# The last batch's second-layer attention output formed turned, with a diagonal of inverse sums, in a graph-attention block

**Trace summary.** How to read it: one execution, slowest core, us unless ns; L and a number is a source line. 1 busy time by engine, 2 the same in 40 slices (tenths; PEclk the granted TensorE clock), 3 DMA queues, 4 the chain that set the end, 5 groups by cost and what they waited for, 6 DMA issues and landing times.

```text
span 144.2 us, 3279 instructions; the slowest of 8 cores (143.6 to 144.2 us)
## 1 busy us (share of the span) xinstructions
PE 137.5 (95%) x1004; PEld 128.3 (89%) x1004; DVE 123.7 (86%) x412; ACT 110.7 (77%) x262; POOL 57.1 (40%) x58
## 2 busy tenths in 40 slices
PE   6999899999999999999999999999999999999970
PEld 2478788999999999999999999999999999987850
DVE  1557999899999999998999489899967999859973
ACT  4373898999999999969898996999987780267410
POOL 2303999507377500186704134521290060520512
PEclk9999999999999999999999999999999999999999
DMA  5799995000000000000000000000010000001122
GB/s 97 177 233 283 283 274 80 2 0 0 5 2 0 0 5 0 2 0 0 7 0 0 0 7 0 0 2 5 16 59 0 5 0 0 0 0 33 44 73 75
DMA packets 6723, 6.38 MB, mean 44 GB/s; under 512 B 817, under 2 KB 6578, under 8 KB 6706
## 3 DMA queue, kind: packets, MB, share of 16 engines
q1 hardware_dynamic: 6706, 6.17, 16.4%
HBM read 5.12 MB, written 1.05 MB: 43 GB/s over the span
## 4 chain that ended last, share of the span: by engine, by line
PE 82%; DMA 4%; ACT 3%; SPq 3%; issue 2%; DVE 2%; POOL 1%; POOLq 1%; ACTq 0%
PE bank L472 46%; PE bank L639 16%; PE bank L490 9%; PE bank L481 6%; DMA x_all<-in_x_dram 4%; PE bank L598 3%; PE bank L528 1%; SPq L254 1%; DVE st L1339 1%; ACT p_all L1006 1%; POOL rs L350 1%; ACT hs L946 1%; PE bank L497 1%; SPq L248 1%; POOLq L34 1%
## 5 line engine op out<-in xcount | busy, mean ns | idle before, releaser
L1006 ACT ACTIVATE p_all<-z_all,negm 128x256 f32<-128x256 f32 x40 | 20.0, 506 | 0.2 <-DVE negm L1466 0.2
L995 ACT ACTIVATE z_all<-z_all,f 128x256 f32<-128x256 f32 x40 | 17.9, 508 | 1.1 <-DVE m L1456 0.9
L1456 DVE CUSTOM_DVE_ANT_0 z_all<-bank,mask 128x256 f32<-128x256 f32 x40 | 14.5, 420 | 2.9 <-PE bank L598 1.9
L390 POOL TENSOR_TENSOR p_all<-p_all,rinv 128x512 f32<-128x512 f32 x7 | 7.2, 1041 | 18.4 <-DVE rinv L1482 18.4
L472 PE MATMUL bank<-pt_hi,wh_hi 128*128 128x256 f32 x64 | 13.6, 293 | 0.0
L639 PE MATMUL bank<-wo_hi,ht_hi 128*128 128x258 f32 x64 | 13.3, 289 | 0.0
L1291 DVE TENSOR_TENSOR pt_lo<-bank,pt_hi 128x512 fp32r<-128x512 f32 x17 | 11.5, 685 | 2.0 <-ACT pt_hi L1022 2.0
L1022 ACT ACTIVATE pt_hi<-bank 128x512 fp32r<-128x512 f32 x17 | 9.9, 593 | 4.1 <-PE bank L490 4.1
L639 PE MATMUL bank<-wo_lo,ht_hi 128*128 128x258 f32 x64 | 12.9, 283 | 0.0
L472 PE MATMUL bank<-pt_hi,wh_lo 128*128 128x256 f32 x64 | 12.7, 279 | 0.0
L1040 ACT ACTIVATE p_all<-bank,minus_one 128x512 f32<-128x512 f32 x16 | 10.9, 685 | 1.8 <-PE bank L472 1.7
(11 more groups left out here) (177 smaller groups left out, 409.8 us busy)
## 6 DMA issues: line engine op xcount, KB each, us to landing
z_all<-in_L_gnn_W_heads_dram SPq DMA_DIRECT2D x4, 256.0 KB, 7.9
hh_all<-in_L_gnn_W_out_dram SPq DMA_DIRECT2D x1, 1024.0 KB, 8.7
x_all<-in_x_dram SPq DMA_DIRECT2D x3, 256.0 KB, 7.6
out_dram<-x_all SPq DMA_DIRECT2D x3, 256.0 KB, 2.9
wij<-in_L_gnn_W_t_dram SPq DMA_DIRECT2D x2, 256.0 KB, 4.6
w_f<-in_L_gnn_w_dram SPq DMA_DIRECT2D x2, 256.0 KB, 6.4
x_all<-in_x_dram SPq DMA_DIRECT2D x2, 128.0 KB, 2.9
p_all<-in_adj_t_dram SPq DMA_DIRECT2D x2, 128.0 KB, 3.3
```

The source lines that it names most:

```text
L995: nc.scalar.activation(z[h][:, i, :], z[h][:, i, :], ACT.Prelu, bias=f1, alpha=SLOPE).then_inc(leaky_ready[h], 1)
L1006: last = nc.scalar.activation(p[h][:, i, :], z[h][:, i, :], ACT.Exp, bias=m, accum_out=rsum[h][:, b, i, :])
L1456: last = nc.vector.tensor_tensor_reduce(z[h][:, i, :], tiles(BANK_ROWS[k][b])[:, h % 2, :], mask[:, i, :], 1.0, -3e38, ALU.add, ALU.max, m ...
```

**Timings so far.**

| | us |
|---|---|
| time, median of 3 runs | 146.38 (146.20 to 146.58) |
| profiled execution | 146.05 |
| its span, slowest of 8 cores (core 0) | 144.2 |
| spans of the 8 cores | 143.6 to 144.2 |
| busy: TensorE, VectorE, ScalarE, GpSimd | 137.5, 123.7, 110.7, 57.1 |
| share of TensorE in the chain that ended last | 82% |

**Computes.**

```python
h = relu(layernorm(x))
x = x + deg * (h @ Wi.T + b) + adj @ (h @ Wj.T)          # 256 nodes, 256 features
h = relu(layernorm(x))
# four attention heads, then one second-layer head over their concatenation
def gat(x, W, a):
    Wh = x @ W;  e = leaky(Wh @ a[:O] + (Wh @ a[O:]).T);  e = where(adj > 0, e, -1e9)
    return softmax(e, axis=-1) @ Wh
h = concat([elu(gat(h, W_heads[k], a_heads[k])) for k in range(4)])
out = elu(gat(h, W_out, a_out))
y = relu(out @ w1 + b1) @ w2 + b2 + out
x = x + layernorm(y) * gamma + beta
```

**Change tried.** For the last batch's two units, `turn_p` no longer transposes: it multiplies the probabilities with a diagonal matrix of the inverse sums, which VectorE makes in `inverse`, so that the result is transposed and normalised at once. `head_out` swaps its operands and gives the output turned (features on partitions); `elu_exp` and `elu_last` then need no scale, and `elu_last` writes straight into the operand of `ffn_hidden`. `turn_out`, `out_high` and `out_plus_b2` of units 3 and 4 go. `add_residual` multiplies the turned output with the identity, and a new `add_bias` brings b2 into the same bank. The rest is orders: every engine's list of stages and the assignment of PSUM banks are new, some stages change engine (the adjacency's conversion from VectorE to ScalarE, `hidden(2)` likewise, some normalisations), and the four filler products ahead of `features(2, 0)` go. The diff is cut to its core; the reordering of the lists is shown only in extracts.

```diff
--- before.py
+++ after.py
+        diag = sb("diag", [P, NT, P])
...
+        TURNED_UNITS = range(BATCHES - 1, BATCHES - 1 + NT)
+
+        def diagonal_made(u):
+
+            return TURNED_UNITS[0] + 2 * (u - TURNED_UNITS[0] + 1)
...
+                if h == LAST and u in TURNED_UNITS:
+                    pe.wait_ge(rinv_ready[h], diagonal_made(u))
+                    _, ts, _, n = unit(u)
+                    for j in range(NT):
+                        last = nc.tensor.matmul(tiles(BANK_PT[h][u])[:, j, n], p[h][:, ts[0], j * P:(j + 1) * P], diag[:, ts[0], :],
+                                                start=(j == 0), stop=(j == NT - 1))
+                    last.then_inc(pt_psum[h], 1)
...
+                if h == LAST and u in TURNED_UNITS:
+                    i = ts[0]
+                    outs = [(tiles(BANK_PV[h][u])[:, i, c * P:(c + 1) * P], c == 0,
+                             [(w2h_w[:, j, c * P:(c + 1) * P], pt_w[:, j, i * P:(i + 1) * P]) for j in range(NT)]) for c in range(DT)]
+                    whole_products(outs).then_inc(pv_psum[h], 1)
+                    return
...
-                pe.wait_ge(ot_hi, u + 1)
+                if u in TURNED_UNITS:
+                    pe.wait_ge(hh_ready[LAST], u + 1)
+                else:
+                    pe.wait_ge(ot_hi, u + 1)
...
+            def add_bias(u):
+
+                pe.wait_ge(late_in, LATE_IN)
+                nc.tensor.matmul(tiles(BANK_Y[u])[:, unit(u)[1][0], :], ones_row[:, :], b2_r[0:1, :], start=True, stop=False)
+
             def add_residual(u):
 
                 ts = unit(u)[1]
                 pe.wait_ge(constants, CONST_IDENT)
+                if u in TURNED_UNITS:
+                    i = ts[0]
+                    pe.wait_ge(hh_ready[LAST], u + 1)
+                    for c in range(DT):
+                        nc.tensor.matmul(tiles(BANK_Y[u])[:, i, c * P:(c + 1) * P], ot_w[:, c, i * P:(i + 1) * P], ident[:, :],
+                                         start=False, stop=False)
+                    return
                 pe.wait_ge(ob2_ready, u + 1)
...
+            pe.wait_ge(columns1_ready, 2)
             turn_h1(2)
-            pe.wait_ge(columns1_ready, 1)
-            warm_up(2, 4)
-            warm_up(2, 4)
-            pe.wait_ge(columns1_ready, 3)
-            features(2, 0)
+            pe.wait_ge(x1_ready, 2)
...
+            add_bias(3)
+            pe.wait_ge(y_ready, 2)
             ffn_hidden(2)
-            pe.wait_ge(y_ready, 2)
+            pe.wait_ge(ex_ready[4], 3)
             turn_p(4, 3)
-            pe.wait_ge(ex_ready[4], 3)
+            pe.wait_ge(z_ready[2], 5)
+            add_bias(4)
             turn_p(4, 4)
             head_out(4, 3)
             head_out(4, 4)
             ffn_output(2)
-            pe.wait_ge(f_full, 3)
-            turn_out(3)
-            pe.wait_ge(z_ready[2], 5)
-            turn_out(4)
             ffn_hidden(3)
             ffn_hidden(4)
             add_residual(3)
@@ -1033,9 +1061,12 @@
                 b, ts, _, _ = unit_of(h, u)
...
-                    act.wait_ge(rinv_ready[h], u + 1)
+                    turned = u in TURNED_UNITS
+                    if not turned:
+                        act.wait_ge(rinv_ready[h], u + 1)
                     for i in ts:
-                        last = nc.scalar.activation(p[h][:, i, :], tiles(BANK_PV[h][u])[:, i, :], ACT.Exp, scale=rinv[h][:, b, i, :])
+                        last = nc.scalar.activation(p[h][:, i, :], tiles(BANK_PV[h][u])[:, i, :], ACT.Exp,
+                                                    scale=1.0 if turned else rinv[h][:, b, i, :])
                 else:
...
+            adjacency_full(0)
             affine_1(0, 0)
+            adjacency_full(1)
             affine_1(0, 1)
             setup_degrees()
...
-            features2_high(3)
             out_high(2)
             leaky(4, 3)
             leaky(4, 4)
             probs(4, 3)
             probs(4, 4)
+            features2_high(3)
             pt_high(4, 3)
+            hidden(2)
             pt_high(4, 4)
             hidden_high(2)
             elu_exp(4, 3)
             elu_exp(4, 4)
-            out_high(3)
-            out_high(4)
             hidden(3)
             hidden(4)
...
-                b, _, t, _ = unit_of(h, u)
+                b, ts, t, _ = unit_of(h, u)
                 dve.wait_ge(p_ready[h], u + 1)
+                if h == LAST and u in TURNED_UNITS:
+                    dve.wait_ge(constants, CONST_IDENT)
+                    nc.vector.reciprocal(rinv[h][:, b, t], rsum[h][:, b, t]).then_inc(rinv_ready[h], 1)
+                    dve.wait_ge(rinv_ready[h], diagonal_made(u) - 1)
+                    nc.vector.tensor_scalar(diag[:, ts[0], :], ident[:, :], rinv[h][:, b, ts[0], :], None, ALU.mult).then_inc(rinv_ready[h], 1)
+                    return
                 nc.vector.reciprocal(rinv[h][:, b, t], rsum[h][:, b, t]).then_inc(rinv_ready[h], 1)
...
+                if u in TURNED_UNITS:
+                    i, n = ts[0], unit(u)[3]
+                    nc.vector.scalar_tensor_tensor(out=ot_w[:, :, n], in0=tiles(BANK_PV[LAST][u])[:, i, :].rearrange("p (c n) -> p c n", c=DT),
+                                                   scalar=1.0, in1=p[LAST][:, i, :].rearrange("p (c n) -> p c n", c=DT),
+                                                   op0=ALU.mult, op1=ALU.max).then_inc(hh_ready[LAST], 1)
+                    return
...
+            inverse(4, 3)
+            inverse(4, 4)
             times_gamma(1)
-            inverse(4, 3)
-            hidden(2)
             output(1)
+            elu_clip(3)
             hidden_low(2)
-            inverse(4, 4)
-            elu_clip(3)
             elu_last(3)
             elu_clip(4)
             elu_last(4)
```

More of the change, by code:

```diff
@@ L122, in gnn_block_kernel @@
         BANK_BIAS = 3
[L123 to L136, removed]
+        BANK_SPREAD = [2, 5, 6, 1]
+        BANK_H1T = [0, 4, 5, 3]
+        BANK_AH = [1, 3, 4, 2]
+        BANK_X1 = [4, 7, 5, 4]
+        BANK_H2T = [0, 4, 1, 0]
+        BANK_L2 = [2, 6, 4, 6]
+        BANK_OT = [2, 7, 1, 0, 0]
+        BANK_FF = [0, 2, 4, 1, 5]
+        BANK_Y = [6, 4, 3, 2, 0]
+        BANK_WH = [[0, 6, 4, 2], [6, 4, 2, 0], [2, 4, 4, 2]]
+        BANK_ROWS = [[2, 2, 0, 1], [3, 3, 6, 4], [7, 3, 2, 0]]
+        BANK_PT = [[3, 7, 1, 3, 0], [0, 1, 1, 6, 0], [2, 1, 4, 0, 0], [0, 0, 5, 1, 0], [0, 5, 1, 5, 1]]
+        BANK_PV = [[0, 6, 5, 7, 0], [1, 0, 0, 6, 0], [2, 1, 1, 2, 0], [3, 7, 4, 3, 0], [1, 7, 5, 6, 7]]
+        HEAD_ORDER = [[1, 3, 2, 0], [3, 1, 2, 0], [1, 2, 3, 0], [0, 3, 2, 1]]
         def tiles(k):
@@ L411, in _ @@
             rstd_1(1)
+            wij_low(0)
             rstd_1(2)
@@ L414, in _ @@
             rstd_1(3)
-            wij_low(0)
             rstd_2(0)
@@ L420, in _ @@
             wij_low(1)
+            x_plus_bias(2)
+            rstd_2(1)
             rstd_1(4)
-            rstd_2(1)
             h1_low(3)
-            x_plus_bias(2)
+            x1_plus_beta(0)
             x_plus_bias(3)
@@ L427, in _ @@
             wo_low(0)
+            normalise(3, 0)
             wo_low(1)
             rstd_2(2)
-            x1_plus_beta(0)
             rstd_2(3)
-            normalise(0, 1)
+            normalise(1, 1)
+            normalise(3, 1)
             normalise(2, 1)
-            normalise(3, 1)
             x1_plus_beta(1)
+            w1_low()
             pt_low(2, 1)
             x1_plus_beta(2)
-            w1_low()
+            w2_low()
             normalise(0, 2)
-            w2_low()
             ht_low(2, 1)
@@ L444, in _ @@
             x1_plus_beta(3)
-            hidden_low(0)
             rstd_3(0)
-            normalise(3, 3)
             ht_low(0, 2)
             out_plus_b2(1)
+            normalise(0, 3)
             hidden_low(1)
             pt_low(4, 2)
+            out_plus_b2(2)
             rstd_3(1)
-            out_plus_b2(2)
-            out_plus_b2(3)
-            out_plus_b2(4)
             rstd_3(2)
@@ L687, in _ @@
             gathered(0)
+            pe.wait_ge(degrees, 2)
             turn_h1(0)
+            spread_a(0)
             spread_bias()
-            spread_a(0)
             own_products(0)
@@ L693, in _ @@
             spread_a(1)
+            pe.wait_ge(deg_b_ready, 2)
+            gathered(1)
+            pe.wait_ge(x1_ready, 1)
+            turn_h1(1)
             spread_a(2)
-            pe.wait_ge(degrees, 2)
-            turn_h1(1)
-            gathered(1)
             own_products(1)
+            neighbour_products(1)
+            turn_h2(0)
             spread_a(3)
-            neighbour_products(1)
-            pe.wait_ge(deg_b_ready, 2)
             gathered(2)
-            turn_h2(0)
-            pe.wait_ge(x1_ready, 1)
+            pe.wait_ge(columns1_ready, 1)
+            features(2, 0)
+            pe.wait_ge(columns1_ready, 2)
             turn_h1(2)
-            pe.wait_ge(columns1_ready, 1)
-            warm_up(2, 4)
-            warm_up(2, 4)
```

(224 more changed lines are left out.)

**Predicted.** The prediction took TensorE to set the end in the tail. Tail +0.13 us, middle nothing and start -0.6 summed to about -0.5 us, so 145.9 us, with a range of 145.1 to 146.9.

**Effect.** The kernel needs nearly the same time, 0.49% less.

The changed kernel takes 145.73 us (median of 6 runs, 145.54 to 145.88) against 146.44 us for the kernel before in the same session (146.20 to 146.70). The ratio is 0.9951, with a 95% interval of 0.9938 to 0.9965: faster by 0.49%, or 0.71 us. The span of the slowest core in the profiled execution went from 144.2 to 143.7 us.

What follows compares the result with a forecast made beforehand.

Steps and rivals of the forecast that it cites:

- its largest term: Start, ahead of the first features: two thirds of the 0.86 us of filler products on the path go, -0.6 us.
- The tail: Behind the last batch's second-layer probabilities: chain gets shorter, TensorE's work longer, and they cancel at +0.13 us.
- the bias rows: Tail: two new bias rows on TensorE, priced as whole products of 256 columns at 0.49 us each, +0.98 us.
- the four products with a diagonal: Tail: they replace the four transposes of the probabilities, 4 x (0.25 - 0.115) = +0.54 us.
- four transposes: Tail: the four transposes of the output go, at 0.115 us each, -0.46 us.
- the stop of 0.55 us: Tail: TensorE's stop between the end of the second pair and the hidden products goes with its eviction, -0.55 us.
- the stop of 0.38 us: Tail: TensorE's pause between the previous unit's hidden products and the second transposes is filled by new work, -0.38 us.
- The conversion moved to ScalarE: Start: new orders move the adjacency conversion off VectorE ahead of the first features' operands; supports the -0.6 us.
- The middle: Between start and tail: filled with TensorE work in either order, so counted as nothing.
- The rival: Start and tail: filler covered a lasting wait, late diagonals cost 0.5 us more, 147.0 us; slower by over 0.3% had chance 0.23.

**Why the prediction came out right, and which steps of it missed.**

The prediction gave 145.9 us, faster by 0.5; measured were 145.73 us against 146.44, faster by 0.71. That it came so close is in part luck: the reason of its largest term failed, another term was mis-sized, and a stretch that it put at nothing brought 0.43 us.

**The main cause.** The gain comes from the new orders ahead of the tail (with the PSUM banks that go with them), not from the turned form. With the new orders and the old tail the kernel took 145.27 us beside 146.57 (ratio 0.9911, 0.9893 to 0.9929); with the turned tail on the old orders it took 146.83 (1.0017, 1.0001 to 1.0032). The turned form takes back part of what the orders bring. Cut at the start of the third batch's neighbour products and at the end of the last second-layer product, the profiled executions differ by -0.56 us at the start, -0.43 in the middle and +0.34 in the tail, mean over the cores, together -0.65. The start's share is the rough one, as it scatters by about half a microsecond between single executions; over all timed runs the new orders with the old tail shortened the mean span by 1.12 us, of which 0.7 fall to the start.

**The tail: right in kind, too small.** The prediction said that the chain gets shorter and TensorE's work longer, and that they cancel at +0.13 us. The tail took 17.84 us instead of 17.50, so +0.34. The mis-sized term is the bias rows. They were priced as whole products of 256 columns, at 0.49 us each, from a row that included a wait; whole products of that size follow each other in 0.43 us, and a bias row took 0.62. Two rows are 1.24 us of TensorE time, not 0.98. The other terms stand: the four products with a diagonal are eight passes of 0.109 us, 0.87 us, against 0.44 for four transposes, so +0.43 where +0.54 was forecast, the stop of 0.55 us between the previous unit's output and the hidden products is gone, and so is the stop of 0.38 us ahead of the second transposes. With the measured sizes the sum is -0.44 - 0.55 + 0.43 + 1.24 - 0.38 = +0.30 us. The rows can't be taken out for their full price, though: without them the tail took 17.35 us, only 0.49 less. TensorE then waited for the previous unit's low part and for both diagonals, which the rows had covered.

**The start: the size held, the reason fell.** The prediction took 0.6 us of the 0.86 us of four filler products on the path of TensorE as removable. The fillers out alone brought nothing (146.68 us beside 146.57, ratio 1.0014, 0.9995 to 1.0033): TensorE then waited 0.92 us in their place for GpSimd's low part of the head weights, which ended 0.10 us ahead of the first features in the kernel before. These fillers, though on the chain that ended last, stood in place of a wait for another engine. In the changed kernel that low part ends 1.35 us earlier, as GpSimd starts its first low part at 8.84 us instead of 15.77, and ScalarE starts on the head weights' high part at 15.04 instead of 16.25. As far as the runs go, the gain is one of all engines together. GpSimd's stage moved alone made the kernel slower (ratios 1.0029 and 1.0040, with and without fillers): it ran beside VectorE's mask, which then took 1.49 us instead of 0.42 on seven of eight cores and held up the second batch's statistics. With ScalarE and VectorE moved and TensorE not, it took 148.05 us, 0.8% more, as ScalarE and TensorE waited for each other. With TensorE moved too, but VectorE's mask left beside GpSimd's low part, it took 146.37 us beside 146.18: half a microsecond won behind the second batch's statistics, and half a microsecond lost ahead of them. Within one execution, that with TensorE not moved and no fillers, the slow mask goes with a later start: the three cores whose mask was issued just ahead of GpSimd's low part, and took 0.42 us, reached the third batch's neighbour products at 33.98 us in the mean, the five others at 34.93.

**The conversion moved to ScalarE** was given as what brings the operands forward. It does not make the adjacency ready sooner: the first product with it starts at 6.91 us, 6.75 before. By the traces it helps VectorE to finish the adjacency's low part early (start 7.17 us instead of 8.36), before GpSimd starts on its own at 8.84; the mask itself now stands at 12.02 us, well behind it. How much of the start's gain needs the conversion is open, as no run moved it, or the mask, alone.

**The middle: left out, and worth 0.43 us.** The prediction counted nothing there, as TensorE was busy in either order. The profile showed it busy all the time, and still there were three stops of 0.14 to 0.22 us, where a product waited for the low part of its operand from VectorE. From the start of the first to the start of the last, the same 750 products took 93.34 us before and 92.92 after, and the new orders with the old tail showed the same 92.92. The changed kernel's trace shows none of these three stops. Whether the new banks have a share in it was not separated from the orders.

**The rival** given in the prediction, 147.0 us (the filler only covers a wait that stays, and the diagonals come late), had part of the truth: the filler did only cover a wait. But the new orders removed that wait, and the diagonals held nothing up: they took 0.29 us each on VectorE, and the second was ready before the bias row ahead of its product was done. With the bias rows left out TensorE did wait for them.

**What to carry to other kernels.**

A filler or warm-up in the chain that ended last has no price of its own: read what would have been waited for, by the engine that finishes just before the next real instruction, and price that. Orders of several engines are one object; take over a part of them, and engines may wait for each other, or an operation that was free may run beside one that blocks it. And a stretch in which the bottleneck engine is "always busy" can still hold half a microsecond: compare its start-to-start times with those of an undisturbed row of the same shape.

**What the runs showed of the hardware.**

A VectorE operation of one input (the mask, 128x512) took 0.42 us with GpSimd idle or past, and 1.49 us when it was issued while GpSimd ran a subtraction of 128x512 with both inputs in SBUF. Over five runs it was so on 34 cores; on the six cores of these runs where the mask was issued first, it took 0.42 us. In the run with all four engines' starts moved, core 0, GpSimd started at 8.08 and ended at 9.86 us; the mask ran from 8.65 to 10.14, so it ended 0.28 us behind GpSimd, as on all 34. Most of its work lay behind GpSimd's end: it waited more than it shared. GpSimd's own operation took 1.78 us there instead of 1.27, with VectorE's subtraction of two inputs (8.05 to 8.73) running as it started. The Trainium skill, in "SBUF — State Buffer", section "Who interferes with whom", says that a VectorE instruction in a two-port mode and a GpSimd instruction share a port pair, that the one issued first holds it for its whole length while the other is blocked, and that a VectorE instruction with two SBUF inputs contends with GpSimd's reads. If the mask ran in such a mode, which the trace doesn't show, it would by that rule start at GpSimd's end and be done by 10.28 us, an estimate; the trace is near it, with 10.14.

A product with a single row of weights (one partition by 256 columns, float32) took 0.31 us per pass and 0.62 us in all, against 0.22 and 0.43 for one of 128 partitions: fewer rows did not make it cheaper.
